# The second attention of a two-layer kernel: where TensorE issues the second pair of maximum products

## The chip, the core and the metric

The kernel runs on one core of one Trainium2 chip. The metric is the time of one execution on the device, in microseconds; lower is better. A core has TensorE (matmuls and transposes), VectorE, ScalarE, GpSimd (POOL in the profile) and SyncE, each with its own instruction stream. They meet through semaphores. Matmuls write PSUM, from which VectorE and ScalarE read.

## The reference

Two layers, each a layer norm, a token mixer and a second branch that are added to the input. The part that matters here is the attention of the second layer, on 4 sequences of 2048 tokens, 16 heads of 16 channels:

```python
def _L1_attn_ref(x, W_q, b_q, W_k, b_k, W_v, b_v, W_o, b_o):
    Q = x @ W_q + b_q; K = x @ W_k + b_k; V = x @ W_v + b_v
    # split into 16 heads of 16 channels
    scores = jnp.einsum('bhid,bhjd->bhij', Qh, Kh) / jnp.sqrt(Dh)
    causal = jnp.tril(jnp.ones((S, S)))
    scores = scores * causal - NEG_BIG * (1.0 - causal)
    attn = jax.nn.softmax(scores, axis=-1)
    vals = jnp.einsum('bhij,bhjd->bhid', attn, Vh)
    return vals.transpose(0, 2, 1, 3).reshape(B, S, d) @ W_o + b_o
```

The rest (a gated recurrence beside a routed attention in layer one, a gated feed-forward branch beside this attention in layer two) runs in other stages of the kernel.

## The kernel before

The stages run one after the other; `attend1` (from L1398) is the second attention and takes 2239 to 3968 us of the profiled span. Behind it, `close` projects and adds.

**Units and groups.** The 16 heads are taken four at a time, so there are 4 x 4 = 16 units, which `pipelined` (L48) runs with two sets of input tiles (in the trace `first_qs`, `first_ks`, `first_v` and `attend_qs`, `attend_ks`, `attend_v`). In a unit the queries stand in four blocks of 512 (q), the keys in tiles of 128 (kt). `GROUPS` lists the pairs (q, kt) that the causal mask leaves: 4 + 8 + 12 + 16 = 40. A group is four scores, one per head (`score`, L1567: keys of a tile against up to 512 queries, narrower on the diagonal), four exponentials on ScalarE (L1617), on the diagonal a mask on POOL for each (L1652), and one weighted sum (`pv`, L1580: four heads, each in 32 columns of the array, eight rows in the trace). Scores use three PSUM banks in turn, so score x waits for the exponential of score x - 3 (`exp_done`). The two head parities stand in different halves of the partitions: heads 0 and 2 in rows 0 to 63, heads 1 and 3 in rows 64 to 127.

**Maximum products.** The scores are computed shifted by each query's maximum, which has to be known before. For this, `pair` (L1539) multiplies 128 queries against up to 512 keys for two heads, first the upper row half, then the lower, into one of two PSUM sides; VectorE reads the maximum of both (L1670, `read`), and `pair` number n waits until number n - 2 has been read (`item_read`). `PAIRS` has 80 entries per unit, two for each group: (q, j, u, kc) is query block, tile of 128 queries in it, head pair, block of 512 keys. Where kc == q the tile lies on the diagonal: the products are (j + 1) x 128 wide, and four small ones add the mask (L1545). The pairs run 44 entries (`LEAD`), or 22 groups, ahead of the scores, into the next unit. On some narrow pairs ride transposes into the same bank: of the peaks (L1550, two instructions) and of the output (L1555, eight), once each per query block.

**Order on TensorE.** `body` (L1583 on) writes it out by hand. For each g: score 3 of group g - 1, score 0 of group g, the pair of even number (half 0), the pair of odd number (half 1), scores 1 and 2 of group g, the weighted sum of group g - 1. With `LEAD` of 44, group g has pairs 2g + 44 and 2g + 45, modulo 80. The weighted sum waits for the four exponentials of its group, and on the diagonal for their masks.

**Other engines.** VectorE reads the pairs in the order of their numbers; ScalarE takes the exponentials in the order of the scores; SyncE loads the next unit's inputs.

Of the kernel before, what the change touches and what calls it, by code (L numbers as in the profile page):

```python
# [79 lines left out]
def wait(e, sem, value):  # L80

    if isinstance(value, int) and value <= 0:
        return
    e.wait_ge(sem, value)  # L84
# [1313 lines left out]
def attend1(nc, parts1, v1, o1, ident, pick, later, early, passed):  # L1398
# [73 lines left out]
    with ExitStack() as ctx:  # L1472
# [52 lines left out]
        def _(e):  # L1525
# [33 lines left out]
            def score(s, g, h):  # L1559
                q, kt = GROUPS[g]  # L1560
                off = max(0, kt - S * q) * P
                x = g * G1 + h
                if kt == 0 and h == 0:
                    e.wait_ge(row_in[q % 2], (s.t * 2 + q // 2 + 1) * 16 * G1)
                wait(e, exp_done, s.t * N + before[x] + 1)
                rows = slice(h % W * HALF, h % W * HALF + R + 1)
                e.matmul(score_ps[:, x % BANKS, off:], ks[s.slot][rows, h // W, kt * P:(kt + 1) * P],  # L1567
                         qs[s.slot][rows, h // W, q * BLOCK + off:(q + 1) * BLOCK], start=True, stop=True)\
                    .then_inc(scores_ready, 1)
# [14 lines left out]
            def body(at):  # L1584
                cur = at(0)
                for g in range(NG):
                    work = {n % 2: (s, t, n, rides) for s, t, n, rides in pairs_at(at, g)}
                    before_, g_ = (cur, g - 1) if g > 0 else (at(-1), NG - 1)
                    if before_ is not None:
                        score(before_, g_, G1 - 1)  # L1590
                    if cur is not None:
                        score(cur, g, 0)
                    for half in range(2):
                        if half in work:
                            pair(*work[half])
                    for h in range(1, G1 - 1):
                        if cur is not None:
                            score(cur, g, h)
                    if before_ is not None:
                        pv(before_, g_)  # L1600

            e.wait_ge(consts, 1)
            pipelined(e, units, 2, body)

        @block.scalar
# [242 lines left out]
```

## Time and profile before

| | |
|---|---|
| median of 3 runs | 4070.66 us (4067.41 to 4073.5) |
| profiled execution | 4065.21 us, its span 4063.5 us |
| TensorE (PE) busy | 3718.5 us, 92% of the span |
| VectorE (DVE) busy | 2932.3 us, 72% |
| ScalarE (ACT) busy | 2279.0 us, 56% |
| GpSimd (POOL) busy | 1501.6 us, 37% |
| mean granted clock of TensorE | 0.921 of 2.4 GHz |
| scores L1567 | 2560 matmuls, 1280 + 1280 in the two sets |
| reads of the maximum L1670 | 1280, 1302.0 us busy, 1060 ns each |
| exponentials L1617 | 2560, 1195.0 us busy, 536 ns each |

The profile is of one execution. An engine's busy time is that of its instructions on their way; idle time in front of a group of instructions is put down to what released it. PE is the matmuls, PEld the weight loads, which overlap matmuls. The chain that ended last follows only the closing stage here (its shares add up to a few per cent), so the second attention has to be read from its waits and from the timeline.

### The profile page before, as it was taken

Reading aid. Unit: us, or ns where it says so; the run is one execution under the profiler, and the core shown is the slowest. Engines: PE = TensorE matmul, PEld = TensorE weight load, DVE = VectorE, ACT = ScalarE, POOL = GpSimd, SP = SyncE. Lnnn points to the kernel's source line nnn. Section 1 sums busy time; section 2 is a strip of 40 time slices with the busy share of each in tenths; the row PEclk is TensorE's granted clock in tenths of the full one; section 3 lists DMA queues with packets and bytes.
Section 4 is the critical chain, followed back from the end, with each engine's and each line's share of the span. In section 5 each row is a group of like instructions: output and inputs, shape, how many; then the busy total and the mean of one; then the engine's idle time right before and its main releaser. Section 6 shows DMA issues by size and latency. Waiting matters only on the chain. (4 is left out here: it accounts for less than half of the span.)

```text
span 4063.5 us, 78472 instructions
## 1 busy us (share of the span) xinstructions
PE 3718.5 (92%) x24368; PEld 2039.4 (50%) x24368; DVE 2932.3 (72%) x4028; ACT 2279.0 (56%) x4283; POOL 1501.6 (37%) x1862
## 2 busy tenths in 40 slices
PE   6758599999999999979996999999999999999997
PEld 3457255555555555457774444444444444444436
DVE  7745688888878788447775888887778787878832
ACT  7833154554545455534441677776667676767761
POOL 1100277777777777844441111111111111111110
PEclk9979699999999999979996899999999998989978
DMA  4348201101101010046665233333333333222107
GB/s 130 119 158 294 108 6 61 61 7 61 58 10 58 9 61 7 9 156 213 209 208 116 38 48 48 47 48 49 48 49 47 49 49 46 39 39 44 31 6 252
DMA packets 261024, 314.66 MB, mean 77 GB/s; under 512 B 65914, under 2 KB 209402, under 8 KB 248314
## 3 DMA queue, kind: packets, MB, share of 16 engines
q1 hardware_dynamic: 260602, 309.43, 29.5%
q8 instruction: 216, 3.54, 0.4%
q14 instruction: 206, 1.69, 0.2%
HBM read 166.11 MB, written 134.22 MB: 74 GB/s over the span
## 5 line engine op out<-in xcount | busy, mean ns | idle before, releaser
L1670 DVE TENSOR_REDUCE attend_part<-attend_item_ps 128x2 f32<-128x1024 f32 (+3 forms) x1280 | 1302.0, 1060 | 327.2 <-PE attend_item_ps L1539 231.2
L1617 ACT ACTIVATE attend_probs<-attend_score_ps 128x512 f32<-128x512 f32 (+3 forms) x2560 | 1195.0, 536 | 567.0 <-PE attend_score_ps L1567 550.8
L888 POOL TENSOR_TENSOR attend_sum_p<-attend_sum_p,attend_probs 128x512 f32<-128x512 f32 x640 | 886.5, 1413 | 234.2 <-ACT attend_probs L862 227.7
L862 ACT ACTIVATE attend_probs<-attend_score_ps,attend_scale_u 128x512 f32<-128x512 f32 x1024 | 625.2, 684 | 583.8 <-PE attend_score_ps L777 577.6
L1652 POOL TENSOR_SCALAR_AFFINE_SELECT attend_probs<-attend_probs 128x128 f32<-128x128 f32 x1024 | 290.2, 292 | 1479.4 <-ACT attend_probs L1617 1462.1
L911 DVE TENSOR_REDUCE attend_part<-attend_item_ps 128x1 f32<-128x512 f32 x1024 | 657.1, 685 | 123.8 <-PE attend_item_ps L787 119.0
L800 PE MATMUL attend_pv_ps<-attend_probs,attend_v 128*64 128x512 f32 x2048 | 469.0, 600 | 0.0
L1567 PE MATMUL attend_score_ps<-attend_qs,attend_ks 49*128 49x512 f32 (+3 forms) x1280 | 392.5, 479 | 15.2 <-ACT attend_probs L1617 13.9
L1567 PE MATMUL attend_score_ps<-first_qs,first_ks 49*128 49x512 f32 (+3 forms) x1280 | 382.7, 472 | 23.7 <-issue 16.4
L1567 PEld LDWEIGHTS attend_score_ps<-attend_qs,attend_ks 49*128 49x128 f32 x1280 | 185.3, 201 | 326.0 <-ACT attend_probs L1617 281.5
L1567 PEld LDWEIGHTS attend_score_ps<-first_qs,first_ks 49*128 49x128 f32 x1280 | 181.4, 199 | 317.5 <-ACT attend_probs L1617 279.2
L1580 PE MATMUL attend_pv_ps<-attend_probs,attend_v 128*32 128x512 f32 (+3 forms) x2560 | 330.9, 592 | 7.3 <-ACT attend_probs L1617 1.5
L1580 PE MATMUL attend_pv_ps<-attend_probs,first_v 128*32 128x512 f32 (+3 forms) x2560 | 324.3, 581 | 6.6 <-ACT attend_probs L1617 1.6
L787 PE MATMUL attend_item_ps<-attend_k_hi,attend_q_hi 64*128 64x512 f32 x1024 | 264.5, 481 | 55.7 <-DVE attend_part L911 28.6
L1539 PE MATMUL attend_item_ps<-first_ks,first_qs 48*128 48x512 f32 (+3 forms) x1280 | 265.4, 443 | 30.2 <-DVE attend_part L1670 21.5
L800 PEld LDWEIGHTS attend_pv_ps<-attend_probs,attend_v 128*64 128x64 f32 x2048 | 136.0, 137 | 252.9 <-issue 201.8
L1539 PE MATMUL attend_item_ps<-attend_ks,attend_qs 48*128 48x512 f32 (+3 forms) x1280 | 250.0, 416 | 11.4 <-DVE attend_part L1670 7.5
L777 PE MATMUL attend_score_ps<-attend_q_hi,attend_k_hi 64*128 64x512 f32 x1024 | 239.3, 446 | 6.5 <-ACT attend_probs L862 3.3
L777 PE MATMUL attend_score_ps<-attend_minus,attend_unit_row 64*128 64x512 f32 x1024 | 214.9, 401 | 0.0
L777 PE MATMUL attend_score_ps<-attend_q_hi,attend_k_lo 64*128 64x512 f32 x1024 | 213.9, 400 | 0.9 <-issue 0.9
L777 PE MATMUL attend_score_ps<-attend_q_lo,attend_k_hi 64*128 64x512 f32 x1024 | 213.1, 399 | 0.0
L787 PEld LDWEIGHTS attend_item_ps<-attend_k_hi,attend_q_hi 64*128 64x128 f32 x1024 | 120.9, 195 | 164.8 <-DVE attend_part L911 125.2
(213 smaller groups left out, 4808.7 us busy)
## 6 DMA issues: line engine op xcount, KB each, us to landing
qk_hi<-project_hi SPq DMA_DIRECT2D x32, 512.0 KB, 4.4
qk_lo<-project_lo SPq DMA_DIRECT2D x32, 512.0 KB, 5.6
attend_v<-v SPq DMA_DIRECT2D x16, 1024.0 KB, 19.2
parts<-between_hi SPq DMA_DIRECT2D x32, 512.0 KB, 3.6
parts<-between_lo SPq DMA_DIRECT2D x32, 512.0 KB, 4.0
v<-between_vs SPq DMA_DIRECT2D x64, 256.0 KB, 3.0
first_qs<-parts SPq DMA_DIRECT2D x48, 256.0 KB, 8.6
first_ks<-parts SPq DMA_DIRECT2D x48, 256.0 KB, 18.7
```

Source lines behind the costliest of these rows:

```text
L777: mm = e.matmul(score_ps[:, y % BANKS], lhs, rhs, start=(n == 0), stop=(n == 3))
L787: e.matmul(item_ps[:, slot], q_hi[rows, s.side, s.q * BLOCK + j * P:s.q * BLOCK + (j + 1) * P], k_hi[rows, s.side, kc * BLOCK:(kc + 1) * B ...
L800: mm = e.matmul(pv_ps[w * DH0:(w + 1) * DH0, :], v[:, s.side, x, w * DH0:(w + 1) * DH0], probs[:, x % RING, w], start=(x == 0), stop=(x == ...
L862: e.activation(probs[:, x % RING, w], score_ps[:, (x * W + w) % BANKS], ACT.Exp, scale=scale_u[:, s.side, w:w + 1]).then_inc(exp_done, 1)
L888: e.tensor_tensor(sum_p[:, s.slot, w], a, probs[:, x % RING, w], ALU.add).then_inc(added_p, 1)
L911: e.tensor_reduce(part[:, w, x // QB, x % QB:x % QB + 1], item_ps[:, slot], AX.X, ALU.max).then_inc(item_read, 1)
L1539: mm = e.matmul(bank[:, w, 0:width], qs[s.slot][rows, u_, tile:tile + P], ks[s.slot][rows, u_, kc * BLOCK:kc * BLOCK + width], start=True, ...
L1567: e.matmul(score_ps[:, x % BANKS, off:], ks[s.slot][rows, h // W, kt * P:(kt + 1) * P], qs[s.slot][rows, h // W, q * BLOCK + off:(q + 1) * ...
L1580: mm = e.matmul(pv_ps[h * HV:(h + 1) * HV, off:], v[s.slot][:, kt, h * HV:(h + 1) * HV], probs[:, (g * G1 + h) % RING, off:], start=(kt == ...
L1617: e.activation(probs[:, x % RING, off:], score_ps[:, x % BANKS, off:], ACT.Exp, scale=DH1 ** -0.5).then_inc(exp_done, 1)
L1652: e.affine_select(out=tile, in_=tile, compare_op=ALU.is_ge, fill=0.0, base=0, pattern=[[1, P]], channel_multiplier=-1).then_inc(masked, 1)
L1670: last = e.tensor_reduce(part[:, u_ * W:(u_ + 1) * W, j, kc], bank[:, :, 0:width], AX.X, ALU.max)
```

## The change

In the body of TensorE's loop the two pairs stood together in front of scores 1 and 2. Now the even pair stays there and the odd pair is issued behind scores 1 and 2, in front of the weighted sum.

```diff
                     if cur is not None:
                         score(cur, g, 0)
-                    for half in range(2):
-                        if half in work:
-                            pair(*work[half])
+                    if 0 in work:
+                        pair(*work[0])
                     for h in range(1, G1 - 1):
                         if cur is not None:
                             score(cur, g, h)
+                    if 1 in work:
+                        pair(*work[1])
                     if before_ is not None:
                         pv(before_, g_)
```

TensorE in a plain group, both pairs full width; `attend_item_ps` holds the maximum products, `attend_score_ps` the scores, `attend_pv_ps` the weighted sum:

```order
 L1539 MATMUL attend_item_ps<-first_ks,first_qs 128x512 [waits attend1_item_read]
 L1539 MATMUL attend_item_ps<-first_ks,first_qs 128x512
-L1539 MATMUL attend_item_ps<-first_ks,first_qs 128x512 [waits attend1_item_read]
-L1539 MATMUL attend_item_ps<-first_ks,first_qs 128x512
-L1567 MATMUL attend_score_ps<-first_qs,first_ks 128x512 [waits attend1_exp_done] x2
+L1567 MATMUL attend_score_ps<-first_qs,first_ks 128x512 [waits attend1_exp_done] x2
+L1539 MATMUL attend_item_ps<-first_ks,first_qs 128x512 [waits attend1_item_read]
+L1539 MATMUL attend_item_ps<-first_ks,first_qs 128x512
 L1580 MATMUL attend_pv_ps<-attend_probs,first_v 32x512 [waits attend1_exp_done]
 L1580 MATMUL attend_pv_ps<-attend_probs,first_v 32x512 x3
```

The second pair's two products, with their wait for VectorE, now stand between the two scores that wait for exponentials and the weighted sum.

TensorE in the group behind it, where the odd pair is masked and carries the output's transposes (`program_pick` and `program_later` make the mask, `attend_u` is the output to be turned):

```order
 L1539 MATMUL attend_item_ps<-first_ks,first_qs 128x512 [waits attend1_item_read]
 L1539 MATMUL attend_item_ps<-first_ks,first_qs 128x512
+L1567 MATMUL attend_score_ps<-first_qs,first_ks 128x512 [waits attend1_exp_done] x2
 L1539 MATMUL attend_item_ps<-first_ks,first_qs 128x256 [waits attend1_item_read,attend1_u_ready]
 L1539 MATMUL attend_item_ps<-first_ks,first_qs 128x256
 L1545 MATMUL attend_item_ps<-program_later,program_pick 128x128 x4
 L1555 MATMUL attend_item_ps<-program_ident,attend_u 128x64 x8
-L1567 MATMUL attend_score_ps<-first_qs,first_ks 128x512 [waits attend1_exp_done] x2
 L1580 MATMUL attend_pv_ps<-attend_probs,first_v 32x512 [waits attend1_exp_done]
 L1580 MATMUL attend_pv_ps<-attend_probs,first_v 32x512 x3
```

All of the odd pair, mask and transposes included, moves behind the scores. VectorE, ScalarE, POOL and SyncE have the same instructions in the same order as before.

## Rows read from the trace of the kernel before

**Rows 1.** Busy us (x instructions) of the whole second attention, summed over windows.
```profile
sum 1729.00, PE 1651.67 PEld 724.30 DVE 1324.09 ACT 1217.15 POOL 289.86; mean PE 412.92 PEld 181.08 DVE 331.02 ACT 304.29 POOL 72.47
```

**Rows 2.** Waits in the second attention: us in total, times, longest.
```profile
PEld attend_score_ps L1567 <- ACT attend_probs L1617: 559.9, 838, 1.7
...
PEld attend_item_ps L1539 <- DVE attend_part L1670: 97.7, 235, 0.9
```

**Rows 3.** Timeline of a plain body: start us, us, engine, line, operation, xcount, [idle before].
```profile
3007.31 0.50 PE L1567 MATMUL attend_score_ps<-attend_qs,attend_ks 49*128 49x512 f32 x2
3007.41 0.43 PEld L1539 LDWEIGHTS attend_item_ps<-attend_ks,attend_qs 48*128 48x128 f32 x4
3007.64 0.62 PE L1539 MATMUL attend_item_ps<-attend_ks,attend_qs 48*128 48x512 f32 x4
3007.84 2.06 ACT L1617 ACTIVATE attend_probs<-attend_score_ps 128x512 f32<-128x512 f32 x4 [0.34 <-PE attend_score_ps L1567]
...
3008.11 0.88 PE L1567 MATMUL attend_score_ps<-attend_qs,attend_ks 49*128 49x512 f32 x2
...
3008.49 0.18 PEld L1567 LDWEIGHTS attend_score_ps<-attend_qs,attend_ks 49*128 49x128 f32 x1 [0.43 <-ACT attend_probs L1617]
...
3008.92 1.07 PE L1580 MATMUL attend_pv_ps<-attend_probs,attend_v 128*32 128x512 f32 x8
...
3009.92 0.50 PE L1567 MATMUL attend_score_ps<-attend_qs,attend_ks 49*128 49x512 f32 x2
```

**Rows 4.** TensorE's timeline: starts of bodies 14, 22, 26 and 38 of one unit.
```profile
3136.99 0.50 PE L1567 MATMUL attend_score_ps<-first_qs,first_ks 49*128 49x512 f32 x2
...
3157.86 0.44 PE L1567 MATMUL attend_score_ps<-first_qs,first_ks 49*128 49x384 f32 x2
...
3166.61 0.50 PE L1567 MATMUL attend_score_ps<-first_qs,first_ks 49*128 49x512 f32 x2
...
3197.93 0.44 PE L1567 MATMUL attend_score_ps<-first_qs,first_ks 49*128 49x384 f32 x2
```

**Rows 5.** Timeline of a body whose second pair waited for VectorE.
```profile
3012.51 0.50 PE L1567 MATMUL attend_score_ps<-attend_qs,attend_ks 49*128 49x512 f32 x2
...
3013.37 0.19 PEld L1539 LDWEIGHTS attend_item_ps<-attend_ks,attend_qs 48*128 48x128 f32 x2 [0.56 <-DVE attend_out L1683]
...
3014.12 1.06 PE L1580 MATMUL attend_pv_ps<-attend_probs,attend_v 128*32 128x512 f32 x8
```

**Rows 6.** TensorE's timeline: masked pairs, 128 and 512 wide, and a ride.
```profile
3147.93 0.41 PE L1555 MATMUL attend_item_ps<-program_ident,attend_u 64*128 64x64 f32 x8
3148.16 0.31 PE L1539 MATMUL attend_item_ps<-attend_ks,attend_qs 48*128 48x128 f32 x2
...
3148.40 0.69 PE L1567 MATMUL attend_score_ps<-first_qs,first_ks 49*128 49x512 f32 x2
...
3172.17 0.63 PE L1539 MATMUL attend_item_ps<-attend_ks,attend_qs 48*128 48x512 f32 x4
...
3172.74 0.78 PE L1567 MATMUL attend_score_ps<-first_qs,first_ks 49*128 49x512 f32 x2
```

**Rows 7.** Timeline where VectorE reads without a pause; body 11 starts at 3129.95.
```profile
3128.42 8.73 DVE L1670 TENSOR_REDUCE attend_part<-attend_item_ps 128x2 f32<-128x1024 f32 x8 [0.76 <-PE attend_item_ps L1539]
...
3129.95 0.38 PE L1567 MATMUL attend_score_ps<-first_qs,first_ks 49*128 49x256 f32 x2
```

**Rows 8.** Windows: length, busy us (x) of PE, PEld, DVE, ACT, POOL, clock, DMA share, GB/s.
```profile
3137.00:3201.00 64.00, 63.51 (x528) 27.72 (x525) 52.07 (x64) 49.64 (x104) 7.70 (x27) 1.00 0.03 6
3904.00:3910.00 6.00, 4.86 (x36) 2.37 (x36) 0.00 (x0) 4.02 (x13) 2.45 (x9) 0.94 0.00 0
3910.00:3916.00 6.00, 5.74 (x19) 1.48 (x22) 0.00 (x0) 4.42 (x9) 0.00 (x0) 0.50 0.01 3
```

**Rows 9.** TensorE's timeline in the last unit, without pairs: two weighted sums.
```profile
3923.36 1.94 PE L1580 MATMUL attend_pv_ps<-attend_probs,attend_v 128*32 128x512 f32 x8
...
3927.43 1.93 PE L1580 MATMUL attend_pv_ps<-attend_probs,attend_v 128*32 128x512 f32 x8
```

## The prediction

> **What bounds the kernel now.** Only the second attention (2239 to 3968 us) is touched. In this stage TensorE is busy 1651.7 of 1729 us, VectorE 1324.1 and ScalarE 1217.2 [rows 1]. These shares don't say that TensorE's own work is the bound, because a matmul that waits behind another is counted as busy. So I went on to the waits: the scores' weight loads wait 559.9 us for the exponentials, the products of the maximum wait 97.7 us for VectorE's reduces [rows 2]. Engines that wait for each other are a loop, and what binds in it can only be read in the order of time.
>
> I call one round of TensorE's loop a body: the last score of the round before (score three), score zero, pair A and pair B of maximum products, scores one and two, the weighted sum of the round before. There are 16 units x 40 = 640 bodies. One plain body [rows 3]: scores three and zero issue at 3007.31. The exponential of score three starts at 3007.84 and takes about 0.60 us (the row's four have 2.06 us together, as each starts before the last one's end), so it is over near 3008.44. Score two writes the bank that this exponential read; its weight load starts at 3008.49 after a wait of 0.43 us, 1.18 us into the body. The weighted sum follows at 3008.92 (+0.43) and the next body at 3009.92 (+1.00). That is a closed loop: score three, its exponential, score two, weighted sum, next score three: 0.53 + 0.60 + 0.05 + 0.43 + 1.00 = 2.61 us. Pairs A and B, at 3007.64, stand in the 1.18 us in which TensorE has to wait for the exponential anyway. **They cost nothing there.**
>
> Two observations make me trust the loop. Bodies have one period whatever their pairs hold: 12 bodies from 3166.61 to 3197.93 took 2.61 us each, 8 from 3136.99 to 3157.86 also 2.61 [rows 4]. And where pair B waited 0.56 us for VectorE, the weighted sum still came at 3014.12, 1.61 us behind the body's start at 3012.51, as in the plain one [rows 3, 5].
>
> Read in this way, 30 of a unit's 40 bodies are in that loop (6 to 10, 14 to 23 and 25 to 39, counted from 0; where the tiles are narrower, the exponential is shorter and the shape the same). The other ten are at the changes of query blocks, where VectorE, a lower clock or both set the pace.
>
> **The change part by part.**
> *Nothing is added or removed.* The same matmuls run on TensorE; the other engines keep their order. There is no new transfer and no new semaphore wait; pair A keeps its place, in cover, at nothing.
> *Scores one and two* move in front of pair B. Score one can go 0.23 us earlier, to no use: score two can't, as it waits for the exponential. In place of pair B there is now a longer wait.
> *Pair B* moves behind score two, onto the loop, between it and the weighted sum. Its price is its time in TensorE's stream. A full pair: pairs A and B together took from 3007.64 to the next score at 3008.11, 0.47 us, so 0.235 each [rows 3]. A pair with a masked tile has narrower products and four more with the mask. Where its tile was 512 wide, both pairs took from 3172.17 to 3172.74, 0.57; less 0.235 that is 0.34. Where it was 128 wide it took from 3148.16 to 3148.40, 0.24 [rows 6]; part of that is a weight load that the stream of score two would cover, so I take 0.20 for this width. The mean over the widths is then near 0.28. Work that rides on a pair comes on top: eight products that turn the output took 0.23 (3147.93 to 3148.16) [rows 6], two that turn the peak a quarter of that, 0.06.
> *The count.* Pair B's number is 2g + 45 modulo 80 in body g. Of a unit's 30 bodies in the loop, 12 have a full pair B and 18 a masked one; the last unit has pairs only up to body 17, so 5 and 4. Full: (15 x 12 + 5) x 0.235 = 185 x 0.235 = 43.5 us. Masked: (15 x 18 + 4) x 0.28 = 274 x 0.28 = 76.7. Rides on a pair B in the loop, one turn (body 7) and three peaks (19, 23, 32) per unit: 16 x 0.23 + 45 x 0.06 = 6.4. Sum **126.6 us**.
> *The ten other bodies.* Where VectorE binds, pair B waits for it with two scores behind it. VectorE ran through for 8.73 us from 3128.42, and three bodies, 3129.95 to 3136.99, took 7.04 [rows 4, 7]. With the scores ahead of the waiting pair they could take 0.35 us less in all, if VectorE allows it: 6 us over the units. At 1.2 GHz a pair in the loop costs twice its price, 0.47: with six such bodies per unit that is at most 15 x 6 x 0.47 = 42. And if the wait that stands before pair B there now covered all of the two scores, the same six would gain up to 0.3 each, 27. Bounds -33 and +42; I take 0, since in these bodies TensorE is mostly bound by its own work, which doesn't change.
> *What is late next.* VectorE reads pair B later in the body, and has two reads in it, 1.09 us each by the eight that took 8.73 [rows 7], in a body that becomes 2.84 us long; ScalarE has four exponentials, 2.06 us. Neither becomes the bound. The mask of the last exponential on POOL gets pair B as cover, but the plain body has no mask, and the same 2.61 us.
> *Bounds of pair B's price.* From below 0.10 us, the distance from one couple's weight loads to the next one's (3007.31 to 3007.41), if its stream ran beside score two's. From above 0.33 for every pair, if its weights were not loaded under cover (3007.31 to 3007.64, score to pair) [rows 3]. I take the steady distance of pairs, since the stream behind score two is continuous. 459 bodies x 0.10 = 46; x 0.33 = 151.
>
> The Trainium skill, "TensorE: Matmul & The Clock Gate", section "Part 3: Packing small matmuls — row/col tiling", says that matmuls in different tiles of the array run concurrently. Score two uses the lower row half and pair B's first product the upper, so by the page this product runs beside score two; the second product needs score two's rows, and by the page too the price is one product's stream. If both were hidden, the sum would be 46 us instead of 126.6. The trace agrees as far as it goes: four products of two pairs took 0.47 us, with each pair's two together.
>
> The profiled execution before took 4065.2 us, 5.5 below the median of 4070.7. 4065.2 + 126.6 = 4191.8; against the median **4197 us**.
>
> **The rivals.**
> *Hidden beside score two (a smaller loss).* Pair B costs 0.10. For it: the other row half. Against: its second product has score two's rows. 4070.7 + 46 = 4117. Chance 7%.
> *The clock falls more often (a larger loss).* TensorE would idle about 0.4 us in each body where it had work. For it: in the last unit, whose pairs are gone, it was busy 4.86 of 6 us from 3904, then the granted clock fell to 0.50 and a body took 4.07 us (3923.36 to 3927.43). Against: from 3137 to 3201 it held 1.00 through every body, wide and narrow [rows 8, 9]. If each of 15 units lost the high clock for four bodies more, each 4.07 + 0.47 - 2.84 = 1.70 us longer, that is 102 us: 4197 + 102 = 4299. It decides once the idle time per body is enough to make the clock fall. Chance 7%.
> The Trainium skill, same page, section "A second HAM failure mode: psum-queue depth-cycling", has short idle times between groups of matmuls send the clock down and up again; this rule speaks against the change. The trace does not show it in the loop's bodies, where the clock stays at 2.4 GHz.
> *VectorE was the bound (faster).* If the scores were late because pair B in front of them waited for the reduces, the new order frees them of those 97.7 us [rows 2]: 4070.7 - 98 = 3973. It decides if in most bodies that wait ends after the exponential. Against: rows 5, where even a wait of 0.56 us ended before. Chance 3%.
> *Nothing changes.* If the weighted sum is held by a wait of its own (exponential or mask) and not by TensorE's stream, pair B stands in that wait: 4071. Against: the same 0.43 us from score two to the sum where no mask is due. Chance 3%.
>
> **How the numbers follow.** The forecast has 80%, with a range of its own of 4150 to 4265: 459 bodies at 0.17 to 0.33, the other ten at 0 to +42. The range for 8 in 10 is widened toward both neighbours: 4130 to 4290. 0.2%, 8 us, is about what a measurement of this kernel can tell from no change. Faster 3%, same 3%, slower 94%.
>
> **What would show it.** Wide bodies of 2.84 us with a full pair B and some 2.9 with a masked one, in place of 2.61. Score two still 1.18 us into the body, the weighted sum at 1.85 instead of 1.61. ScalarE's and VectorE's busy time as before, their waits for TensorE up by about the same 127 us each. The granted clock as before, low only at the change of units. The forecast is wrong if the period stays at 2.61, if the sum starts 0.43 us behind score two, or if the low clock appears in the middle of units.

## The result: 4231.9 us, and the profile after

| | before | after |
|---|---|---|
| median of 4 runs each | 4069.03 us (4065.37 to 4073.50) | 4231.93 us (4223.98 to 4268.64) |
| profiled execution, its span | 4065.21, 4063.5 us | 4232.51, 4230.8 us |
| mean granted clock | 0.921 | 0.910 |

The changed kernel takes 1.0417 times as long, 95% interval 1.0356 to 1.0479: some 163 us more in the runs and 167 in the two traces. That is 35 us above the forecast of 4197 and inside its range. In the ratios of the experiments below, executions that were slower than the others of the same kernel by a state of their own are left out, two of five for both_behind and two of five for load_late_new, so for these two the ratio is lower than that of the medians. The top of the page of the changed kernel, with the busy times and the granted clock:

```profile
PE 3822.5 (90%) x24368; PEld 2084.2 (49%) x24368; DVE 2956.1 (70%) x4028; ACT 2267.5 (54%) x4283; POOL 1501.4 (35%) x1862
...
PEclk9888799999999999799978888989898899979868
```

The matmuls are the same 24368; PE has 104 us more of busy time, VectorE 24 more, ScalarE 12 less.

**The plain body.** The timeline of the changed kernel, the body that answers to [rows 3]:

```profile
3273.49 0.50 PE L1567 MATMUL attend_score_ps<-first_qs,first_ks 49*128 49x512 f32 x2
...
3273.82 0.40 PE L1539 MATMUL attend_item_ps<-attend_ks,attend_qs 48*128 48x512 f32 x2
...
3274.02 2.06 ACT L1618 ACTIVATE attend_probs<-attend_score_ps 128x512 f32<-128x512 f32 x4 [0.79 <-PE attend_score_ps L1567]
3274.05 0.39 PE L1567 MATMUL attend_score_ps<-first_qs,first_ks 49*128 49x512 f32 x1
...
3274.67 0.49 PE L1567 MATMUL attend_score_ps<-first_qs,first_ks 49*128 49x512 f32 x1 [0.23 <-ACT attend_probs L1618]
...
3274.77 0.62 PE L1539 MATMUL attend_item_ps<-attend_ks,attend_qs 48*128 48x512 f32 x2
...
3275.32 1.06 PE L1580 MATMUL attend_pv_ps<-attend_probs,first_v 128*32 128x512 f32 x8
...
3276.32 0.50 PE L1567 MATMUL attend_score_ps<-first_qs,first_ks 49*128 49x512 f32 x2
```

Scores three and zero issue at 3273.49 and score two at 3274.67, again 1.18 us into the body, though score one went earlier. Then comes pair B, and the weighted sum is at 1.83 where it was at 1.61. The body takes 2.83 us where it took 2.61. Twelve bodies of this unit (bodies 26 to 37), starts as in [rows 4], TensorE's timeline:

```profile
3253.14 0.50 PE L1567 MATMUL attend_score_ps<-first_qs,first_ks 49*128 49x512 f32 x2
...
3287.65 0.44 PE L1567 MATMUL attend_score_ps<-first_qs,first_ks 49*128 49x384 f32 x2
```

34.51 us for twelve, 2.88 each, where they took 31.32 [rows 4]: the loop as forecast. The waits of the second attention, answering to [rows 2]:

```profile
PEld attend_score_ps L1567 <- ACT attend_probs L1618: 709.5, 1127, 1.7
ACT attend_probs L1618 <- PE attend_score_ps L1567: 682.3, 627, 4.5
DVE attend_part L1671 <- PE attend_item_ps L1539: 319.9, 446, 4.0
...
PE attend_score_ps L1567 <- DMA first_qs<-attend_row: 15.2, 6, 3.1
...
PEld attend_item_ps L1539 <- DVE attend_part L1671: 6.9, 28, 0.3
PE attend_score_ps L1567 <- DMA attend_qs<-attend_row: 6.3, 3, 2.6
```

TensorE's wait for VectorE in front of a pair is all but gone, 6.9 us for 97.7. The longer waits for ScalarE stand in the hole that pair B left. New among them are waits for a DMA: scores wait for `first_qs` and `attend_qs` from `attend_row`. These are the four copies of 2 KB at L1512 that write the negative peak of a query block as a further row beside the queries; a score may not start before its block's row has landed. Before, two units had such a wait, of 4.4 and 1.2 us; now there are nine.

**Where the time went.** I summed the body periods over the 16 units, from score three's start to the next one's (from the traces, us; units and bodies are counted from 0):

| bodies of a unit | before | after | difference | of it the loop's price |
|---|---|---|---|---|
| 0 to 5 | 312.5 | 279.6 | -32.9 | 0 |
| 6 to 11 | 244.7 | 274.8 | +30.1 | 17 |
| 12 to 17 | 259.1 | 355.9 | +96.8 | 20 |
| 18 to 39 | 910.1 | 985.1 | +75.0 | 69 |
| all | 1726.4 | 1895.4 | +169.0 | about 106 |

The last column takes the median period of each of the 30 loop bodies over 15 units, after less before, with body 14 at 0.23, as it is where the clock is high: 6.9 us per unit in all, 104 over 15 units and 2 in the last, which has few pairs. So about 106 of the 169 us is the loop. The rest, some 63, is nearly all in bodies 0 to 17: 33 us gained in bodies 0 to 5, 13 lost in 6 to 11, 77 lost in 12 to 17. In body 12 TensorE meets the first score of query block 2. Its timeline there (changed kernel, unit 8):

```profile
3203.61 0.33 PE L1567 MATMUL attend_score_ps<-first_qs,first_ks 49*128 49x128 f32 x1
3206.63 0.79 PE L1567 MATMUL attend_score_ps<-first_qs,first_ks 49*128 49x512 f32 x1 [2.70 <-DMA first_qs<-attend_row]
...
3213.85 0.79 PE L1567 MATMUL attend_score_ps<-first_qs,first_ks 49*128 49x512 f32 x2
...
3218.34 0.79 PE L1567 MATMUL attend_score_ps<-first_qs,first_ks 49*128 49x512 f32 x2
...
3223.07 0.79 PE L1567 MATMUL attend_score_ps<-first_qs,first_ks 49*128 49x512 f32 x2
```

TensorE stands idle for 2.70 us, and two of the bodies behind it take 4.49 and 4.73 us. Windows of the changed kernel, columns as in [rows 8]: bodies 0 to 11 of this unit, bodies 12 to 17, the rest up to body 38:

```profile
3172.80:3203.60 30.80, 28.41 (x242) 13.02 (x238) 27.20 (x33) 21.08 (x50) 9.11 (x33) 1.00 0.91 120
...
3203.61:3232.30 28.69, 25.99 (x113) 10.41 (x109) 15.28 (x14) 12.77 (x25) 0.29 (x1) 0.55 0.09 30
3232.30:3287.65 55.35, 52.20 (x431) 23.36 (x428) 40.69 (x51) 39.14 (x81) 6.58 (x23) 0.99 0.03 7
```

and of the kernel before, the same unit up to body 12 (but for its first microsecond), then bodies 12 to 17:

```profile
3098.00:3132.00 34.00, 32.91 (x237) 15.00 (x234) 26.20 (x33) 21.45 (x49) 8.27 (x31) 0.75 0.90 133
3132.00:3147.40 15.40, 15.10 (x112) 6.07 (x108) 14.00 (x13) 12.67 (x25) 0.82 (x3) 1.00 0.01 1
```

Bodies 12 to 17: 28.69 us at a granted clock of 0.55 against 15.40 at 1.00, with the same matmuls. Ahead of them it is the other way round, 1.00 after and 0.75 before. In the loop itself the clock holds 0.99.

**Why the row comes late.** SyncE's queue in the changed kernel, and what its DMAs took from issue to landing (12 us from 3174; KB each, median us):

```profile
3175.45 3.04 SPq L1394 DMA_DIRECT2D attend_qs<-parts  x6
3178.70 2.95 SPq L1394 DMA_DIRECT2D attend_ks<-parts  x6
3181.85 1.50 SPq L1395 DMA_DIRECT2D attend_v<-v  x1
3183.50 2.44 SPq L1512 DMA_DIRECT2D first_qs<-attend_row  x4
```

```profile
attend_qs<-parts SPq DMA_DIRECT2D x6, 256.0 KB, 9.6
attend_ks<-parts SPq DMA_DIRECT2D x6, 256.0 KB, 19.1
attend_v<-v SPq DMA_DIRECT2D x1, 1024.0 KB, 24.2
```

The next unit's inputs, 4 MB, are issued at the unit's start, and the four small copies behind them. `attend_v`, issued at 3181.85, lands 24.2 us later, near 3206.1; the score that waits for the copies issues at 3206.63. The Trainium skill, "DMA: Bandwidth & Descriptors", section "Queues, rings and completion order", has descriptors of one issuing engine taken in ring order on each DMA engine. The trace agrees as far as it goes: the score behind the copies of 2 KB went 0.5 us after the megabyte in front of them was in (the trace has no landing of the copies themselves). Before, the load began at 3099.56 and body 12's score was due at 3132.02, 32.5 us later; now the two are 28.2 us apart (3175.45 to 3203.61), because bodies 0 to 11 take 30.8 us where they took 35.1. That is the clock's doing, 1.00 for 0.75, and not the shorter wait for VectorE: the kernel before had one unit with a load behind it (unit 6) whose bodies 0 to 11 ran at 1.00 throughout, and there the same thing happened in the old order (its window, then TensorE's timeline at body 12).

```profile
2877.52:2907.58 30.06, 27.42 (x243) 12.49 (x239) 27.01 (x33) 21.54 (x50) 8.89 (x33) 1.00 0.90 110
```

```profile
2912.35 0.79 PE L1567 MATMUL attend_score_ps<-first_qs,first_ks 49*128 49x512 f32 x1 [4.45 <-DMA first_qs<-attend_row]
```

So the row was late in the old order as well for a unit that starts at the high clock. Before there was one such unit, now there are eight. Over the 16 units, bodies 0 to 5 had the low clock for 219 us before and for 118 after. Why they have it less in the new order was not tested; in the load_late kernels below it is 153 us in the old order and 138 in the new.

### The profile page after: what moved, and what is told of

It is laid out like the page before. It is cut to its first block and busy times, and to the rows that moved or that the text cites. A ratio compares the mean times of both kernels' runs of the same rounds, so it can differ in the third digit from the quotient of the medians.

```text
span 4230.8 us, 78472 instructions
## 1 busy us (share of the span) xinstructions
PE 3822.5 (90%) x24368; PEld 2084.2 (49%) x24368; DVE 2956.1 (70%) x4028; ACT 2267.5 (54%) x4283; POOL 1501.4 (35%) x1862
## 5 line engine op out<-in xcount | busy, mean ns | idle before, releaser
L1671 DVE TENSOR_REDUCE attend_part<-attend_item_ps 128x2 f32<-128x1024 f32 (+3 forms) x1280 | 1327.1, 1063 | 470.0 <-PE attend_item_ps L1539 323.0
L1618 ACT ACTIVATE attend_probs<-attend_score_ps 128x512 f32<-128x512 f32 (+3 forms) x2560 | 1181.3, 537 | 748.7 <-PE attend_score_ps L1567 739.1
L1653 POOL TENSOR_SCALAR_AFFINE_SELECT attend_probs<-attend_probs 128x128 f32<-128x128 f32 x1024 | 289.6, 294 | 1649.1 <-ACT attend_probs L1618 1630.9
L1567 PE MATMUL attend_score_ps<-attend_qs,attend_ks 49*128 49x512 f32 (+3 forms) x1280 | 460.9, 498 | 58.1 <-ACT attend_probs L1618 48.5
L1567 PE MATMUL attend_score_ps<-first_qs,first_ks 49*128 49x512 f32 (+3 forms) x1280 | 439.4, 468 | 81.5 <-ACT attend_probs L1618 47.8
L1567 PEld LDWEIGHTS attend_score_ps<-attend_qs,attend_ks 49*128 49x128 f32 x1280 | 205.5, 210 | 461.5 <-ACT attend_probs L1618 350.3
L1567 PEld LDWEIGHTS attend_score_ps<-first_qs,first_ks 49*128 49x128 f32 x1280 | 192.6, 196 | 452.7 <-ACT attend_probs L1618 359.2
L1539 PE MATMUL attend_item_ps<-first_ks,first_qs 48*128 48x512 f32 (+3 forms) x1280 | 340.2, 438 | 19.7 <-DVE attend_part L1671 12.6
L1580 PE MATMUL attend_pv_ps<-attend_probs,attend_v 128*32 128x512 f32 (+3 forms) x2560 | 350.0, 623 | 1.5 <-POOL attend_probs L1653 1.1
L1539 PE MATMUL attend_item_ps<-attend_ks,attend_qs 48*128 48x512 f32 (+3 forms) x1280 | 349.2, 432 | 0.1
L1545 PE MATMUL attend_item_ps<-program_later,program_pick 64*128 64x128 bf16 x2048 | 206.3, 237 | 0.0
```

Source lines behind the costliest of these rows:

```text
L1539: mm = e.matmul(bank[:, w, 0:width], qs[s.slot][rows, u_, tile:tile + P], ks[s.slot][rows, u_, kc * BLOCK:kc * BLOCK + width], start=True, ...
L1580: mm = e.matmul(pv_ps[h * HV:(h + 1) * HV, off:], v[s.slot][:, kt, h * HV:(h + 1) * HV], probs[:, (g * G1 + h) % RING, off:], start=(kt == ...
L1618: e.activation(probs[:, x % RING, off:], score_ps[:, x % BANKS, off:], ACT.Exp, scale=DH1 ** -0.5).then_inc(exp_done, 1)
L1653: e.affine_select(out=tile, in_=tile, compare_op=ALU.is_ge, fill=0.0, base=0, pattern=[[1, P]], channel_multiplier=-1).then_inc(masked, 1)
L1671: last = e.tensor_reduce(part[:, u_ * W:(u_ + 1) * W, j, kc], bank[:, :, 0:width], AX.X, ALU.max)
```

## The experiments

Their sums by bodies, made like those above, and the time at a clock of 0.50 from the stage's first score to its last, in us:

| kernel | median us | ratio to before, 95% | 0-5 | 6-11 | 12-17 | 18-39 | low clock |
|---|---|---|---|---|---|---|---|
| before | 4069.0 | 1 | 312.5 | 244.7 | 259.1 | 910.1 | 312 |
| after | 4231.9 | 1.0417 (1.0356-1.0479) | 279.6 | 274.8 | 355.9 | 985.1 | 444 |
| v_late_new | 4180.4 | 1.0275 (1.0235-1.0316) | 289.6 | 269.4 | 295.5 | 980.9 | 322 |
| v_late_old | 4066.3 | 0.9978 (0.9966-0.9989) | 308.9 | 241.6 | 250.3 | 912.5 | 289 |
| pair_b_mid | 4078.5 | 1.0012 (0.9999-1.0025) | 297.0 | 246.9 | 277.7 | 912.4 | 316 |
| both_behind | 4491.4 | 1.0971 (1.0912-1.1030) | 361.5 | 308.7 | 325.6 | 1123.4 | 671 |
| load_late_new | 4175.5 | 1.0160 (1.0103-1.0216) | 286.3 | 281.6 | 287.5 | 984.3 | 350 |
| load_late_old | 4047.9 | 0.9935 (0.9916-0.9954) | 292.0 | 237.9 | 274.8 | 911.7 | 265 |
| load_late_mid | 4041.5 | 0.9915 (0.9891-0.9940) | 306.9 | 241.7 | 255.9 | 908.6 | 295 |
| extra_load_old | 4114.1 | 1.0101 (1.0079-1.0123) | 296.1 | 240.8 | 329.9 | 911.1 | 360 |
| double_b_new | 4317.6 | 1.0580 (1.0548-1.0611) | 309.2 | 303.0 | 315.4 | 1044.0 | 373 |
| double_b_old | 4090.4 | 1.0026 (1.0010-1.0041) | 275.9 | 295.4 | 257.6 | 915.1 | 197 |
| double_a_new | 4185.9 | 1.0243 (1.0216-1.0270) | 267.7 | 321.7 | 275.3 | 982.0 | 228 |
| mid_late_double_a | 4077.6 | 0.9995 (0.9975-1.0016) | 285.2 | 258.4 | 268.9 | 915.5 | 201 |

The kernel before had medians of 4072.0 to 4075.6 us beside the experiments.

### Is it the load in front of the row copies?

In v_late_new and v_late_old the next unit's `v`, 1 MB, goes out in body 3 behind the copies (the diff is cut; the new order and the old one are otherwise untouched):

```diff
-    e.dma_start(v[:], at_step(v1, t)).then_inc(arrived, 16)
+    if with_v:
+        e.dma_start(v[:], at_step(v1, t)).then_inc(arrived, 16)
...
+                    if g == V_AT and at(1) is not None and not (isinstance(at(1).t, int) and at(1).t == 0):
+                        s = at(1)
+                        e.dma_start(v[s.slot][:], at_step(v1, s.t)).then_inc(unit_in[s.slot], 16)
```

> The changed order, but the 1 MB load of the next unit's v is issued in body 3 behind the four copies of the peak row that body 12 waits for, not ahead of them. Theory A (in the changed kernel bodies 0 to 11 became shorter, body 12 now comes before the copies have passed the load in the DMA queue, TensorE stands still for some 3 us and then has the low clock in bodies 12 to 17): the stall goes, bodies 12 to 17 of a unit fall from 22.6 us (median) to the 16.3 us of the units without a stall; over the stage 356 - 262 = 94 us less, 4232 - 94 = 4138 us. Theory B (the clock falls because TensorE idles 0.4 us in each body, wherever the load stands): bodies 12 to 17 stay near 22 us, time within 15 us of 4232.

> The order before the change with the same late load of v. Control. Theory A: the stall at body 12 was met by one unit of 16 only (23.4 us in bodies 12 to 17 instead of 15.4), so the time falls by about 8 us or stays: 4060 to 4070. Theory B: no difference, 4069. If it falls by more than 30 us, the load's place costs something that has nothing to do with the stall.

Bodies 12 to 17 fell from 355.9 to 295.5 us in the new order, and only from 259.1 to 250.3 in the old one. So the load's place is the cause of most of the excess there. But two units still had a body 12 of 4.0 and 4.1 us, three low stretches of 17 to 27 us began in bodies 12 to 17, and bodies 0 to 5 grew by 10 us: the total of 4180 is above the 4138 that the first theory gave. With the whole load behind the copies, in body 4:

```diff
+    LOAD_AT = 4
...
-                if at(1) is not None and not (isinstance(at(1).t, int) and at(1).t == 0):
-                    load(at(1))
...
+                    if g == LOAD_AT and at(1) is not None and not (isinstance(at(1).t, int) and at(1).t == 0):
+                        load(at(1))
```

> The changed order, with the whole load of the next unit (q, k and v) issued in body 4, behind the copies of the peak row. Theory A (the row copies stand behind the load in the queue, which makes the stall at body 12): no unit stalls at body 12, bodies 12 to 17 at 16.3 us in all of them; with v alone moved three units still stalled there and the time was 4180, so now 4140 to 4165. If the load comes too late for body 18, where the next unit's pairs begin, a new stall shows there and eats the gain. Theory B (idle time in the loop makes the clock fall at body 12): low clock stays in bodies 12 to 17, 4180 or more.

> The order before the change, same late load. Control for load_late_new: theory A 4045 to 4070, as one unit stalled at body 12 and the late v gave 4066. The ratio of load_late_new to this one is the price of the loop alone: 122 us by the sum over the bodies (6 to 11 and 18 to 39: 105 us, 14 to 17: 17 us), so some 3%.

No score waits for a row copy in either trace. Body 12, 4.6 to 6.0 us in eight units of the changed kernel, is over 3 us in one (4.2). The time of 4175.5 lies between the two theories' ranges. Bodies 12 to 17 take 287.5 us in the new order and 274.8 in the old, 12.7 apart. The old order, at 259.1 before, got worse there: five of its units stand still for 1.4 to 2.2 us in front of body 12's first score, for nothing that the profile names, and its bodies 12 to 17 have the low clock for 44 us in all.

```profile
3332.10 0.49 PE L1568 MATMUL attend_score_ps<-first_qs,first_ks 49*128 49x512 f32 x1 [2.19 <-issue]
```

What still separates the two is mainly the loop: the medians of the 30 loop bodies differ by 7.0 us per unit, 105 us over 15 units, and the traces by 123.3. In its runs the new order scattered, from 4116 us at a mean clock of 0.939 to 4214 at 0.910. One unit shows how: windows of its bodies 6 to 11, first the new order, then the old.

```profile
2829.46:2854.58 25.12, 25.12 (x120) 10.56 (x116) 13.85 (x15) 10.60 (x24) 4.28 (x15) 0.50 1.01 148
```

```profile
2786.41:2801.23 14.82, 14.35 (x121) 6.15 (x118) 12.60 (x15) 10.50 (x24) 3.77 (x14) 1.00 1.04 123
```

Both came from a low clock at the change of units. The old order was back at 1.00, the new one stayed at 0.50 for these six bodies, which took 10.3 us longer; 1.2 of that is the loop's price.

### Is a stall by itself enough?

extra_load_old has the old order and one more load of 1 MB per unit, into a tile that nobody reads, in front of the row copies:

```diff
+        spare, spare_in = sb("spare", [P, KT, G1 * HV]), sem("spare_in")
...
+                wait(e, spare_in, (s.t - 1) * 16)
+                e.dma_start(spare[:], at_step(v1, s.t)).then_inc(spare_in, 16)
...
+            e.wait_ge(spare_in, 16 * (units - 1))
```

> The order before the change with 1 MB more of load per unit (the next unit's v a second time, into a tile that nothing reads), between the load and the copies of the peak row. Theory A: the copies land 5 to 7 us later, body 12 stalls in nearly every unit and bodies 12 to 17 then have the low clock, as in the changed kernel, though pair B stands in the wait: bodies 12 to 17 of 25 us or more in place of 15.4, time 4150 to 4270. Theory B (only the idle time of the new order makes the clock fall): a stall of 5 us at body 12 with the clock at 1.00 behind it, bodies 12 to 17 near 20 us, time near 4140 or less.

Neither theory had it right: the time of 4114 is below the first one's range, and the clock does fall, which the second one excluded. The stall appears, and longer than in the changed kernel (TensorE's timeline and the waits of the second attention; L1571 is the score):

```profile
2932.03 0.32 PE L1571 MATMUL attend_score_ps<-first_qs,first_ks 49*128 49x128 f32 x1
2938.91 0.79 PE L1571 MATMUL attend_score_ps<-first_qs,first_ks 49*128 49x512 f32 x1 [6.56 <-DMA first_qs<-attend_row]
...
```

```profile
PE attend_score_ps L1571 <- DMA first_qs<-attend_row: 31.3, 7, 6.6
...
PE attend_score_ps L1571 <- DMA attend_qs<-attend_row: 16.4, 6, 4.6
```

The clock falls behind it, but it comes back sooner. Windows of bodies 13 to 17 behind a stall, extra_load_old and then the changed kernel:

```profile
2941.49:2956.28 14.79, 14.79 (x96) 5.60 (x92) 12.01 (x11) 11.24 (x22) 0.00 (x0) 0.85 0.00 0
```

```profile
3209.22:3232.30 23.08, 23.08 (x97) 8.68 (x93) 13.24 (x12) 10.86 (x21) 0.00 (x0) 0.50 0.00 1
```

14.79 us at 0.85 for the same five bodies that take 23.08 at 0.50 in the new order. Over the units, 13 stretches at the low clock began in bodies 12 to 17 of extra_load_old, 9.7 us long in the mean (6.8 to 17.1); in the changed kernel 10 began, 19.8 us long in the mean, five of them 27 us or more. So two things meet in the 77 us: the late row starts the low clock, and in the new order the low clock lasts longer.

### What does pair B cost, and where?

pair_b_mid puts pair B between score one and score two, in the hole; load_late_mid does so with the late load:

```diff
-                    for half in range(2):
-                        if half in work:
-                            pair(*work[half])
-                    for h in range(1, G1 - 1):
-                        if cur is not None:
-                            score(cur, g, h)
+                    if 0 in work:
+                        pair(*work[0])
+                    if cur is not None:
+                        score(cur, g, 1)
+                    if 1 in work:
+                        pair(*work[1])
+                    if cur is not None:
+                        score(cur, g, 2)
```

both_behind puts both pairs behind score two:

```diff
-                    for half in range(2):
-                        if half in work:
-                            pair(*work[half])
                     for h in range(1, G1 - 1):
                         if cur is not None:
                             score(cur, g, h)
+                    for half in range(2):
+                        if half in work:
+                            pair(*work[half])
```

> Pair B between score one and score two, so ahead of the wait for the exponential. Theory A (pair B costs only because it stands behind score two, on the loop): wide bodies 2.61 us again, time as before within 15 us, 4055 to 4085. Rival C (what costs is that the two pairs are apart, since weight loads and VectorE's reads lose their rhythm): bodies of 2.75 us or more, 4150 or more. A second stall at body 12 is possible where the bodies 0 to 5 get shorter as in the changed kernel: then up to 60 us on top, seen in bodies 12 to 17 alone.

> Both pairs behind score two. Theory A (price of a pair is its own time in TensorE's stream, 0.235 us a full one, and adds up): wide plain bodies 2.84 + 0.235 = 3.08 us, bodies in the loop 459 x 0.24 = 110 us more than in the changed kernel, some 4340 us if the low clock stays as it is there. Rival C (the price is for the separation of the pairs): no more than 2.84 us, at or below 4232.

TensorE's timeline, two bodies' starts in pair_b_mid:

```profile
3186.87 0.50 PE L1567 MATMUL attend_score_ps<-first_qs,first_ks 49*128 49x512 f32 x2
...
3189.48 0.50 PE L1567 MATMUL attend_score_ps<-first_qs,first_ks 49*128 49x512 f32 x2
```

and a body in both_behind:

```profile
3382.77 0.73 PE L1567 MATMUL attend_score_ps<-first_qs,first_ks 49*128 49x512 f32 x3
3383.95 0.49 PE L1567 MATMUL attend_score_ps<-first_qs,first_ks 49*128 49x512 f32 x1 [0.45 <-ACT attend_probs L1617]
3384.06 0.86 PE L1539 MATMUL attend_item_ps<-attend_ks,attend_qs 48*128 48x512 f32 x4
3384.85 1.06 PE L1580 MATMUL attend_pv_ps<-attend_probs,first_v 128*32 128x512 f32 x8
3385.84 0.50 PE L1567 MATMUL attend_score_ps<-first_qs,first_ks 49*128 49x512 f32 x2
```

The body takes 2.61 us with pair B in the hole and 3.07 with both pairs behind score two, 0.46 more, with score two at 1.18 again. That is 0.23 per pair, whichever it is: the price is the pair's own time behind score two, and score one had no part in it. both_behind took some 150 us more than I expected. It has 671 us at the low clock, 227 more than the changed kernel; how much of the 150 us that is, no run separates.

double_b_old and double_b_new issue the two products of pair B twice (the second time over the first, so that only TensorE's work grows), in the old and in the new order:

```diff
-                    for w in (1, 0):
+                    for last, w in [(m == 0, w) for m in range(n % 2, -1, -1) for w in (1, 0)]:
...
-                                      ks[s.slot][rows, u_, kc * BLOCK:kc * BLOCK + width], start=True, stop=(kc < q))
+                                      ks[s.slot][rows, u_, kc * BLOCK:kc * BLOCK + width], start=True, stop=(kc < q or not last))
```

> The order before the change, with every pair B issued twice. Theory A: the second couple also stands in the wait for the exponential (pair B ended 0.8 us into the body, score two is due at 1.18), so plain bodies stay at 2.61; only bodies with a late or masked pair B, where less than 0.23 us is left, get longer: 4072 to 4130. If products cost their time wherever they stand: 459 x 0.235 = 108 us, 4180.

> The changed order, with the two products of every pair B issued twice (same result). Theory A (a pair B costs its time in TensorE's stream, since it stands between score two and the weighted sum): wide bodies with a full pair B go from 2.84 to about 3.07 us, 459 bodies x 0.2 = 92 us or more on 4232, so 4310 to 4420 with the low clock lasting as long or longer. Rival C (the price is a fixed one for the separation): 4232 within 20.

A body of double_b_new in TensorE's timeline:

```profile
3335.70 0.50 PE L1567 MATMUL attend_score_ps<-first_qs,first_ks 49*128 49x512 f32 x2
...
3336.89 0.49 PE L1567 MATMUL attend_score_ps<-first_qs,first_ks 49*128 49x512 f32 x1 [0.21 <-ACT attend_probs L1618]
3337.00 0.86 PE L1539 MATMUL attend_item_ps<-attend_ks,attend_qs 48*128 48x512 f32 x4
3337.79 1.06 PE L1580 MATMUL attend_pv_ps<-attend_probs,first_v 128*32 128x512 f32 x8
3338.79 0.50 PE L1567 MATMUL attend_score_ps<-first_qs,first_ks 49*128 49x512 f32 x2
```

The body takes 3.09 us, 0.25 more than with pair B once. In the old order the same products left bodies 18 to 39 at 915.1 us, 5.0 above before, against 58.9 more in the new one (1044.0 less 985.1; the masked pairs' mask isn't doubled). In front of score two a second pair B is covered; behind it, it is paid. Bodies 6 to 11 of double_b_old grew by 50.7 us all the same, by stalls that the next section comes to.

### Why does the low clock last longer?

One idea: in each body of the new order TensorE has nothing to do where pair B was. double_a_new puts work into that place, pair A's two products twice, and else is the changed kernel (in the diff above, `range(1 - n % 2, -1, -1)`); mid_late_double_a is load_late_mid with the same.

> The changed order, with pair A issued twice, in the wait for the exponential that the change left open. Theory B2 (after a stall the low clock lasts 24 to 37 us in the changed order and 7 to 14 us in the one before, because TensorE has less to do per body): with the hole filled the low clock after body 12 is short again, bodies 12 to 17 below 20 us, and the time falls below 4232 though more is computed: 4170 to 4215. Theory A alone (the low clock's length has nothing to do with that hole): 4232 or more, as low-clock bodies get longer by the added products.

> Pair B between scores one and two, late load (4041 in its runs), and pair A issued twice. If more work in the wait brings the high clock back sooner at the change of units too, bodies 0 to 5 fall from 20.2 us toward 15: 3980 to 4035. If the low clock there comes from the stall alone and ends when it ends, the added products cost in those bodies: 4041 to 4080.

double_a_new computes more than the changed kernel and takes 46 us less. Bodies 0 to 5 of one unit, windows of the changed kernel and then of double_a_new:

```profile
3295.01:3318.03 23.02, 22.10 (x122) 11.11 (x122) 13.77 (x17) 11.02 (x26) 4.87 (x17) 0.50 0.84 103
```

```profile
3275.93:3294.87 18.94, 18.52 (x134) 10.37 (x134) 12.90 (x15) 10.82 (x26) 4.82 (x17) 0.74 0.75 95
```

12 matmuls more, at a clock of 0.74 for 0.50, and 4 us less. Apart from the last unit, its stretches at the low clock are 3 to 17 us long, in the changed kernel 7 to 65; low clock in all 228 us for 444. It also has new stalls, most of them of 1.8 to 4.2 us around body 7, which the profile puts down to nothing, and bodies 6 to 11 take 47 us more, for them and the short low clock behind them. In mid_late_double_a the low clock fell too, from 295 to 201 us, but the kernel did not gain: 4077.6 against 4041.5, the second of the two cases that I had expected. Here filler paid only where the low clock was long.

**The stalls that the profile puts down to nothing.** The three kernels that issue a pair twice with the early load have them around body 7, load_late_old has them at body 12, and from unit 5 to 13 every kernel has one of some 3 us at body 0 of each odd unit. The traces say more than the waits do. In the second attention of before, after, load_late_old, double_a_new, double_b_old and double_b_new, TensorE has 64 such idle times of over 1.2 us. Each of them ends 1.5 to 2.1 us behind the end of a transfer of 16 KB on the DMA queue that the profile calls instruction. There are only 124 to 132 such transfers in the stage of a kernel, one in 13 us or more. The waits for a row copy have no such fixed distance: 0.0 to 8.9 us in the changed kernel. So in these stalls TensorE most likely waits for its own instructions. No run moved these transfers, so this is not shown.

**A better version.** load_late_mid takes 4041.5 us, ratio 0.9915 (0.9891 to 0.9940). It beats the kernel before by 0.85% and the changed one by 190 us.

> Pair B between scores one and two, with the late load. The middle place made bodies 0 to 5 shorter (297 against 312.5 us in the stage) and gave it back at body 12 (277.7 against 259.1 in bodies 12 to 17). Theory A: with the stall gone the gain stays: 4035 to 4060, below the kernel before. Rival: bodies 0 to 5 were shorter only because the low clock had moved away from them, and it comes back: 4060 to 4080.

Most of its gain is the late load: load_late_old has 0.9935, and the two intervals overlap, so pair B's middle place is not shown to add anything.

## Why the prediction was right, and which step failed

- **The loop** of score three, its exponential, score two and the weighted sum holds. Score two stayed at 1.18 us, the weighted sum came at 1.83 (said: 1.85), the plain body takes 2.83 to 2.85 us (said: 2.84). ScalarE's and VectorE's waits for TensorE rose by 132 and some 140 us (said: 127 each). pair_b_mid and double_b_old show the cover in front of score two, both_behind and double_b_new the price behind it.
- **Pair B's price.** A full one costs 0.23 to 0.25 (said: 0.235), a masked one of 512 columns 0.37 (bodies 28 and 29; said: 0.34). The term is some 20 us too large all the same: 106 for 126.6. I gave every one of the 30 loop bodies the price of its kind of pair. Bodies 10, 22, 25 and 39 have narrow scores or stand at a change of blocks or units, and there the period changed by +0.08, +0.04, -0.10 and 0.00 us. Four bodies at 0.24 to 0.28 in 15 units are 14 to 17 us.
- **VectorE's wait** in front of pair B went, as said, and was worth about what I had for it. Bodies 0 to 5 of a unit at the high clock take 15.3 us before (15.30 and 15.43 in units 6 and 15) and 14.8 to 15.1 after, some 7 us over the units (said: 6). But these bodies gained 32.9 us. The other 26 go with the low clock, which they have for 118 us in place of 219. I had no term for it.
- **The step that failed** is "The ten other bodies", taken at 0 within -33 and +42, with "There is no new transfer and no new semaphore wait" before it. The instructions are the same, but a wait that TensorE had met in two units it now met in nine: body 12's score for the row copies. I had read SyncE's queue for what the change moves on it, which is nothing, and not for what comes due earlier when a unit starts at the high clock, although unit 6 of the trace before has the stall. It costs what bodies 12 to 17 have over their loop price, 77 us, nearly twice the upper bound for all ten. (A few us of it are a low clock that began at the change of units and reached into bodies 12 to 17.) With the 33 gained and some 19 in bodies 6 to 11 and 18 to 39 over their loop price, 106 - 33 + 77 + 19 is the 169 of the traces, where I had 126.6. That the total fell into the range owes something to these errors' opposite signs.
- **"The granted clock as before, low only at the change of units"** is refuted: 444 us at the low clock in the stage for 312, and 200 for 24 in bodies 12 to 17. The 24 also show that "only at the change of units" was not quite so before. The text gave "the low clock appears in the middle of units" as what would make the forecast wrong, and it does appear there.
- **The rival "the clock falls more often"** (4299, 7%) was right that there is more of the low clock, and wrong on what starts it. It said that the idle time in each body makes the clock fall. In the loop it does not: 0.99 in 55 us of bodies with a hole in each. Behind the stall at body 12 it does fall; the hole at most makes the low clock last. The Trainium skill, "TensorE: Matmul & The Clock Gate", section "HAM oscillation — how this bites in real kernels", describes matmuls that come back from a wait for a DMA to a lowered clock. The trace agrees: 2.70 us of idle time, then 0.50. By the section "A second HAM failure mode: psum-queue depth-cycling" of the same page of the Trainium skill, drawn on in the prediction, short idle times between groups of matmuls, frequent enough, send the clock down and up. The trace does not show it here: 0.99 over the 55 us of loop bodies.
- **The rival "hidden beside score two"** (4117) falls: 0.23 in both_behind for each pair, not 0.10. The Trainium skill, "TensorE: Matmul & The Clock Gate", section "Part 3: Packing small matmuls — row/col tiling", has matmuls in different tiles of the array run concurrently. The trace agrees for the two products of a pair: four products of two pairs add 0.46 us, two products' streams and not four. **"VectorE was the bound"** falls too, as the 97.7 us of waits went and the loop didn't follow.

**What stays open.** That the hole in each body is what keeps the clock low is supported by double_a_new, not shown: PE counts as busy throughout behind the stall in either order (23.08 of 23.08, 14.79 of 14.79), so its busy time doesn't tell the two apart. What decides whether a unit starts at the high clock is open too. It is most of what bodies 0 to 5 differ by: 312.5 us with 219 at the low clock before, 297.0 with 169 in pair_b_mid, 279.6 with 118 after, 275.9 with 71 in double_b_old, which has the old order.

## What to carry to other kernels

Find the wait that ends last in the loop, and put independent matmuls in front of the instruction that waits, not behind it: the same pair was free before score two and cost 0.23 us behind it. When a change lets one stretch run faster, list what the next stretch needs from a queue, and when that lands; here a copy of 2 KB queued behind 4 MB came when the 4 MB had. And send urgent small copies ahead of a bulk load that nobody needs yet: that alone gave 0.65% here. A stall that a change seems to cause may already be there in one unit of the old trace, so look at all units, and at the clock of each, before you take one for the rule.

## What the hardware showed that I had not expected

- A stall of about 3 us is followed by much more lost time at the low clock than the stall itself: in unit 8, 2.70 us of waiting and 13.3 us more than before over the six bodies, of which about 1 us is the loop's price.
- Behind the wait for the row, low stretches are 9.7 us in the mean in the old order (extra_load_old, after stalls of up to 6.56 us) and 19.8 in the new (after stalls of up to 3.1 us), with the same matmuls in another order.
- More work can take less time: double_a_new has 1280 matmuls more (25648 for 24368) than the changed kernel and is 46 us faster, with a mean clock of 0.934 for 0.910.
- Idle times of TensorE that the profile puts down to nothing, 64 of 64 over 1.2 us in six traces, end 1.5 to 2.1 us behind a transfer of 16 KB on the instruction queue.
